# Second layer of a two-layer graph kernel: masked scores in PSUM, the leak as a multiplication and a maximum

### Which function is being tuned?

```python
h = jnp.maximum(_layernorm(x, axis=-1), 0.0)
h = h @ W.T + b_W
e = (h @ a1)[:, None] + (h @ a2)[None, :] + b_a[0]
e = jnp.where(e > 0, e, 0.2 * e)                 # the leak
scores = jnp.where(adjacency > 0, e, -9e15)
attention = jax.nn.softmax(scores, axis=1)
x = x + attention @ h
```

### What does the change do?

One of the four PSUM banks of edge scores (`ps[7]`) is taken out of their ring and holds the masked scores of one part of a tile at a time (a tile has one part, or two where its first columns were scored with the tile before). Out of that bank the leak is a multiplication into SBUF and a maximum with it, part by part. The tile's 5 own scores get a leak of their own.

```diff
-        T_ps, WT_ps, out_ps = (ps[0], ps[1], ps[6], ps[7]), ps[2:4], ps[4:6]
+        T_ps, WT_ps, out_ps, raw_ps = (ps[0], ps[1], ps[6]), ps[2:4], ps[4:6], ps[7]
...
-            return ([(0, tail, (t - 1) % 4, first - GIVEN[(t - 1) % QT][0])] if tail else []) + [(tail, n, t % 4, 0)]
+            return ([(0, tail, (t - 1) % 3, first - GIVEN[(t - 1) % QT][0])] if tail else []) + [(tail, n, t % 3, 0)]
...
-                if t >= 4:
-                    pe.wait_ge(s_taken, taken(t - 2))
+                if t >= 3:
+                    pe.wait_ge(s_taken, taken(t - 1))
...
-                last = nc.tensor.matmul(T_ps[t % 4][:, 0:n * P], column[:, 0:1].to_broadcast([P, P]),
+                last = nc.tensor.matmul(T_ps[t % 3][:, 0:n * P], column[:, 0:1].to_broadcast([P, P]),
...
-                for a, b, bank, at in window(t):
-                    nc.vector.scalar_tensor_tensor(out=sc[p][:, K + a * P:K + b * P], in0=T_ps[bank][:, at * P:(at + b - a) * P],
-                                                   scalar=s1, in1=m[:, a * P:b * P], op0=ALU.add,
+                for k, (a, b, bank, at) in enumerate(window(t), taken(t) + 1):
+                    raw, part = raw_ps[:, 0:(b - a) * P], sc[p][:, K + a * P:K + b * P]
+                    nc.vector.scalar_tensor_tensor(out=raw, in0=T_ps[bank][:, at * P:(at + b - a) * P], scalar=s1,
+                                                   in1=m[:, a * P:b * P], op0=ALU.add,
                                                    op1=ALU.subtract).then_inc(s_taken, 1)
-                dve.wait_ge(s_taken, taken(t + 1))
+                    dve.wait_ge(s_taken, k)
+                    link(nc.vector.tensor_scalar(part, raw, LEAK, None, ALU.mult))
+                    link(nc.vector.tensor_tensor(part, raw, part, ALU.max))
                 dve.wait_ge(s_go[q], go_before[q] + 16 * K * (t // GR1 + 1))
-                link(nc.vector.tensor_scalar(sc[p][:, 0:K], GO[q][:, 0:K, D], s1, None, ALU.add))
-                whole = sc[p][:, 0:K + n * P]
-                link(nc.vector.scalar_tensor_tensor(out=whole, in0=whole, scalar=LEAK, in1=whole, op0=ALU.mult,
-                                                    op1=ALU.max))
+                own, whole = sc[p][:, 0:K], sc[p][:, 0:K + n * P]
+                link(nc.vector.tensor_scalar(own, GO[q][:, 0:K, D], s1, None, ALU.add))
+                link(nc.vector.scalar_tensor_tensor(out=own, in0=own, scalar=LEAK, in1=own, op0=ALU.mult, op1=ALU.max))
                 link(nc.vector.tensor_reduce(negm[:, p:p + 1], whole, AX.X, ALU.max))
```

### What does the profiler show before the change?

One profiled execution on the slowest core, in us unless ns is written; L12 is line 12 of the kernel. 1 busy time (PEld: TensorE's weight loads), 2 busy tenths in 40 slices (PEclk: granted clock), 3 DMA queues, 4 the chain that ended last, 5 costly groups with the idle time before them and its releaser, 6 DMA issues.

```text
span 1797.8 us, 21638 instructions
## 1 busy us (share of the span) xinstructions
PE 1091.8 (61%) x5729; PEld 826.5 (46%) x5729; DVE 1053.4 (59%) x4249; ACT 965.5 (54%) x2795; POOL 1092.0 (61%) x1121
## 2 busy tenths in 40 slices
PE   6883878687867776787756305444444544454546
PEld 4651545455544554555446105444333444344445
DVE  6974678768776777687765114434444444444446
ACT  4653657677766667676667504443433443343334
POOL 1355666666666656566663675766666666666671
PEclk9996879889888887888887556867778767777778
DMA  9998989799979997999921221222222222222221
GB/s 368 421 377 313 345 323 399 289 342 389 393 262 347 358 364 253 344 367 369 360 51 37 52 54 41 55 51 51 52 51 52 54 52 52 51 51 52 53 52 28
DMA packets 90472, 358.43 MB, mean 199 GB/s; under 512 B 23653, under 2 KB 36328, under 8 KB 57576
## 3 DMA queue, kind: packets, MB, share of 16 engines
q1 hardware_dynamic: 49128, 277.05, 39.2%
q0 software_dynamic: 34304, 71.42, 15.2%
q10 hardware_dynamic: 6912, 8.52, 1.3%
HBM read 344.18 MB, written 12.72 MB: 199 GB/s over the span
## 4 chain that ended last, share of the span: by engine, by line
issue 32%; PE 26%; POOL 17%; DVE 7%; ACT 6%; another core or an unknown queue 6%; DMA 5%; SPq 0%; ACTq 0%; POOLq 0%; DVEq 0%
PE ps L580 14%; POOL arena L965 9%; POOL arena L973 6%; DMA arena<-in_adj_dram 3%; PE ps L557 2%; PE ps L1027 2%; PE ps L567 2%; ACT prod L1215 2%; DMA arena<-tab,idx_shared 2%; PE ps L1050 2%; PE ps L1008 1%; ACT diag L1234 1%; POOL arena L542 1%; DVE arena L1443 1%
## 5 line engine op out<-in xcount | busy, mean ns | idle before, releaser
L965 POOL DMA_INDIRECT arena<-tab,idx_own x320 | 329.8, 1030 | 164.5 <-issue 86.5
L580 PE MATMUL ps<-arena,diag 128*128 128x130 f32 x640 | 143.5, 402 | 406.9 <-issue 405.2
L542 POOL DMA_INDIRECT arena<-tab,idx_own x320 | 308.6, 964 | 97.5 <-issue 97.5
L580 PEld LDWEIGHTS ps<-arena,diag 128*128 128x128 f32 x640 | 127.9, 299 | 448.8 <-issue 446.2
L1027 PE MATMUL ps<-arena,fold 128*128 128x512 fp8e4 x1024 | 299.4, 438 | 33.4 <-DMA arena<-in_adj_dram 22.3
L537 POOL DMA_INDIRECT arena<-tab,idx_shared x216 | 206.0, 954 | 181.5 <-remote 101.8
L973 POOL DMA_INDIRECT arena<-tab,idx_shared x216 | 208.9, 967 | 154.3 <-DVE idx_shared L1493 84.3
L600 ACT COPY arena<-ps 128x512 f32<-128x512 f32 (+1 forms) x120 | 52.9, 489 | 459.2 <-remote 395.2
L1050 PE MATMUL ps<-arena,R 128*128 128x154 f32 x736 | 144.8, 357 | 108.5 <-ACT R L1187 38.4
L1215 ACT ACTIVATE prod<-prod,arena 128x128 f32<-128x128 f32 x528 | 203.4, 390 | 0.0
L1050 PEld LDWEIGHTS ps<-arena,R 128*128 128x128 f32 x736 | 133.0, 239 | 133.0 <-issue 50.8
(11 more groups left out here) (200 smaller groups left out, 2348.3 us busy)
## 6 DMA issues: line engine op xcount, KB each, us to landing
arena<-in_adj_dram SPq DMA_DIRECT2D x256, 1024.0 KB
arena<-tab,idx_own POOLq DMA_INDIRECT x640
arena<-tab,idx_shared POOLq DMA_INDIRECT x432
tab<-arena ACTq DMA_DIRECT2D x16, 260.0 KB, 7.3
tab<-tw ACTq DMA_DIRECT2D x32, 130.0 KB
res<-in_x_dram SPq DMA_DIRECT2D x8, 512.0 KB, 11.7
out_dram<-arena SPq DMA_DIRECT2D x64, 64.0 KB
prod<-in_L_gnn_Wq_dram SPq DMA_DIRECT2D x1, 64.0 KB
```

What stands on the lines that cost most here:

```text
L542: pool.indirect_dma_start(out=GO[q][:, s, :], out_offset=None, in_=tab1, in_offset=bass.IndirectOffsetOnAxis(ap=idx_own[:, t, s:s + 1], ax ...
L580: last = nc.tensor.matmul(out_ps[p][:, 0:ROW], lhs, rhs, start=s == 0, stop=s == K + n - 1)
L965: pool.indirect_dma_start(out=G[t % GR][:, s, :], out_offset=None, in_=tab0, in_offset=bass.IndirectOffsetOnAxis(ap=idx_own[:, t, s:s + 1] ...
```

### How fast was the old version?

| | |
|---|---|
| timed, median of 3 | 1601.14 us |
| the profiled execution, first to last instruction (its span; no other time of its own is recorded) | 1797.8 us |
| TensorE matmul busy | 1091.8 us (61%) |
| VectorE busy | 1053.4 us (59%) |
| ScalarE busy | 965.5 us (54%) |
| GpSimd busy | 1092.0 us (61%) |
| mean granted TensorE clock | 0.797 |

### What was expected?

The prediction named no single bound, with GpSimd the fullest engine. It took the added 1.5 to 1.7 us of VectorE a tile as hidden in slack, so it forecast no change: 1601.5 us, range 1596 to 1609.

### What happened to the run time?

The kernel now needs 1.1% less time.

The changed kernel takes 1583.28 us (1582.28 to 1586.38, three runs) against 1601.14 us: the ratio is 0.9886 with a 95% interval of 0.9872 to 0.9900, so it is 1.1% or 18 us faster. Timed again later it took 1583.78 us, ratio 0.9884 (0.9868 to 0.9900).

The account below looks back on a forecast made before the run.

Parts of the forecast that it names:

- No single row names the bound: Second layer's row tiles: of 400 us GpSimd is busy 268, TensorE 165, VectorE 156; GpSimd fullest, no bound named.
- The price, +1.5 to +1.7 us of VectorE a tile: Second layer's tile loop: added multiplications, maxima and 5-column leak, less the old leak's 968 ns, all before the negated maximum.
- 8.6 us of slack: Second layer: negated maximum ended at 1385.49, its exponential began at 1394.12, so a longer VectorE chain would not be awaited.
- the 197 us: Profiled span above the timed median; taken out of the 64 tiles, 3.1 us each, it would leave 5.5 us of slack.
- Three banks instead of four cost nothing: Score banks of the second layer: the new wait asks for scores the exponentials before TensorE's transposes already needed; no cost.
- The end gets shorter by 0.7 us: Last tile: work behind the last gather shrinks by some 0.7 us, 0.97 less 0.26.

### Why was the prediction wrong?

It forecast no change (1601.5 us, range 1596 to 1609); the kernel takes 1583.28 us. The main cause of the gain: GpSimd, which issues the gathers, paces the second layer, and before the change VectorE's leak over 773 columns, with both inputs in SBUF, held up the gathers that started while it ran. In a profile of the kernel before that spans 1600.2 us, 51 gathers were held by 23.8 us in all. With the masked scores in PSUM only a leak of 5 columns still has two inputs from SBUF, no gather met it, and that loss is gone; 3.9 us are given back at the end.

The step that failed: the prediction let the change act through VectorE's own time alone, and put what VectorE's operations do to GpSimd's gathers at nothing, without a reason. That term measured 24.8 us less of gathers.

- **"No single row names the bound": wrong, and it hid the failed step.** The prediction saw that GpSimd was the fullest engine and left it there. In the profiles whose span agrees with the timed runs GpSimd has nothing between gathers but 0.30 us of issue. From the first gather of the layer to the end of the last it is 695 us before (890.4 to 1585.5) and 670 us after (891.5 to 1561.7). Once GpSimd sets the pace, the question is not how long VectorE works but whether it disturbs GpSimd. The prediction never asked it, though the first profile showed a gather of 1.19 us beside a running leak and neighbours of 0.94.
- **The price, +1.5 to +1.7 us of VectorE a tile: right in size.** Busy time rose by 1.44 us a tile. In the middle of the kernel it is free: a second reduction of 0.96 us in every tile, with one SBUF input, cost 3.8 us in all, most of it behind the last gather.
- **That the chain to the negated maximum has 8.6 us of slack: wrong, though what followed from it, that VectorE's length hardly counts, came true.** The slack was read from a profile that spans 1797.8 us against 1601.14 timed. In the profile of 1600.2 us the exponential starts 0.04 us after the negated maximum ends, and ScalarE waits for it 380.4 us in all. The length is free for another reason: GpSimd, which the layer waits for, never waited for a slot that this chain frees, for no gap between its gathers is longer than 0.31 us. So that part came true by luck. The prediction corrected the slack for the 197 us, but took the order of events from the same profile. In that profile only 21 gathers were held by the leak, by 7.1 us, and GpSimd had 101.8 us of waits between its gathers that the later profiles lack; most of the loss that the change removes was not there to be seen. What made that execution longer is not settled.
- **Two SBUF inputs are what holds, not length.** An operation of 0.97 us with two SBUF inputs added to every tile of the changed kernel cost 31.5 us; one of 0.96 us with one input 3.8 us. A gather grows by what is left of the operation: 0.467 us of growth for 0.465 us left. This is the rule of the Trainium skill, page "SBUF — State Buffer", section "Who interferes with whom": a VectorE instruction with two SBUF inputs contends with a GpSimd instruction that reads SBUF. The section describes the contention as an exclusive lock whose order of issue decides who blocks. The traces agree, down to the order: with the masked scores moved from PSUM to SBUF, 22 gathers that started 0.05 us or more into the maximum lost 4.2 us, and 14 that met it but started first or closer lost 0.01 us. The multiplication of that kernel reads only one input from SBUF and held gathers too, 20 of them by 2.5 us. The section also says that `tensor_scalar` can enter a mode of VectorE that uses both ports and can then contend. The same section says of `tensor_tensor`, as an inference, that it does not stall descriptor generation; these gathers were held by one, the 22 above, and for them the measurement decides.
- **Three banks instead of four cost nothing: right.** The kernel before with three banks took 1601.90 us, ratio 0.9997.
- **The end gets shorter by 0.7 us: wrong in sign.** From the last gather's end to the end of the span it is 14.7 us before and 18.6 us after. The prediction counted only the work on the last tile's own scores. Before the change, when the last gather ends, VectorE has reached the maximum over the next-to-last tile; after it, VectorE is still in the second part of that tile's leak, so the longer chains of both tiles count. With the old leak put back in the last two tiles that stretch is 14.7 us and the kernel takes 1578.15 us, ratio 0.9857 to the kernel before; three tiles bring no more (1578.32 us).
- **The sum as it stands.** 24.8 us less of gathers for the own slots, 1.1 us later start of the layer's gathers, 3.9 us longer end: 19.8 us of the 19.9 between the two spans, 1600.2 and 1580.3. The timed medians lie 17.9 us apart. A second profile of the changed kernel spans 1583.1 us; its end is 20.9 us instead of 18.6, because TensorE ran the last tile's weighted rows at a granted clock of 0.50 instead of 1.00.

### What carries over to other kernels?

Where GpSimd issues gathers back to back, price a VectorE operation by where its inputs lie: one with two SBUF inputs, or a fast SBUF-to-SBUF one such as the multiplication here, holds the gathers that start while it runs, and more work out of PSUM can be the better buy. Without a PSUM bank to spare, cutting the operation in two already brought some 70% of the gain here (1589.04 us). Where that costs more VectorE time, keep the short form in the last tiles, where hardly a gather is left to disturb. And where a profile spans 12% more than the timed runs, take neither slack nor order from it before a second profile agrees.

### What did the runs show of the hardware?

- A VectorE operation with two SBUF inputs that runs at a gather's start lengthens it by what is left of it, counted from 0.13 us after the start: 51 of 51 meetings with the old leak, 0.467 us for 0.465 us. Over twelve profiles of these kernels 290 gathers were held so, each by what was left to within 0.02 us. If the gather starts first, or less than about 0.05 us after the operation, it is not lengthened (nor were three that started 0.06 us after one).
- A multiplication of 384 fp32 columns took 386 ns from SBUF to SBUF and 558 ns out of PSUM; the faster one has a single SBUF input and held gathers too (20, by 2.5 us in all), the slower one did not.
- A maximum of the same 384 columns took 564 ns with both inputs in SBUF and 558 ns with one in PSUM: PSUM cost nothing there, and only the first held gathers.
- The engines keep step: VectorE's turn begins with a gather's landing (345.9 us of waits before its spreading products, all for that), so the same operation meets the same gather turn after turn. Therefore the loss isn't what chance would give. With a gather every 1.25 us, chance alone would give an operation 0.97 us long some 18 us over 64 tiles (an estimate: (0.97 - 0.13)² / (2 x 1.25) a tile). The operation added to the changed kernel cost the gathers 31.2 us, the old leak, in another place of the turn, 23.8 us.
- The end of the kernel depends on TensorE's clock: the 22 matmuls of the last tile's weighted rows were busy for 2.7 us at a granted 1.00 (2.4 GHz) and 5.1 us at 0.50 (1.2 GHz), in two executions of the same kernel.
